# Feature-major halves after the first normalisation: transposing DMAs instead of TensorE transposes and a ScalarE eviction

## The chip, the cores and the metric

One core of one Trainium2 chip runs the whole program in one launch. The metric is the device time in microseconds, the median of repeated executions. Engines are named as in the profile: PE (TensorE), DVE (VectorE), ACT (ScalarE), POOL (GpSimd) and SP (SyncE, which here only issues DMAs).

## The reference

64 independent graphs of 128 nodes with 128 features, `x` of 64 x 128 x 128 f32 and an integer adjacency `adj` of 64 x 128 x 128. Four graph layers follow each other, each with a residual and a normalisation over the features:

```python
x = _layernorm(x + _L0_gnn_ref(x, adj, W, a))        # attention: softmax over neighbours, then weights @ (x W^T)
x = _layernorm(x + _L1_gnn_ref(x, adj, weight, ...)) # three GRU layers on summed messages
x = _layernorm(x + _L2_gnn_ref(x, adj, W, a))        # attention again, with elu
x = _layernorm(x + _L3_gnn_ref(x, adj, a0..a3, b))   # sigmoid edge weights by kind
```

The change lies behind the first normalisation, at the hand-over from the first attention to the GRU layers.

## The kernel before, in words

The 64 graphs are 16 groups `g` of four, a group being one tile of 128 nodes (partitions) by 4 x 128 features. Groups are worked on in 8 pairs (halves u = 0, 1 of a pair). All engines run their own loops and meet only at semaphores. `X[:, g]` is the state node-major in f32. The GRU layers need it three ways: `NP[:, g]`, two f16 halves (high and low part, 2 x 512 columns), node-major; `TP[:, g]`, the same two halves feature-major (transposed 128 x 128 block by block); and `HT[:, g]`, their sum feature-major in f32.

The first attention stage is a software pipeline over pairs. In its round i every engine works on pair i and on the pairs behind it, in an order written out by hand:

- PE (`attention`, L373): scores of pair i (L381 to L387), transposes of the weights of pair i-1 (L394), then for pair i-3 the sixteen f16 transposes of NP into a PSUM bank per group (L407), the product with the neighbours of pair i-1 (L420), and `Wh` of pair i (L429). All matrix products appear as L319.
- ACT (`attention`, L648): scaled scores of pair i (L656), weights of pair i-1 (L662), for pair i-3 the copy of the transposed halves from PSUM to TP (L672, in the profile L612, 128 x 1024 f16), exponentials of pair i (L686), the high half of pair i-2 into NP (L693, also L612), `Wh` of pair i (L699).
- DVE (`attention`, L955): L962 and L966 for the scores of pair i, L969, L972, then the normalisation of pair i-2 (`ln_norm`, L902, eight pieces of 128 x 128, which waits for `rstd`), the residual sum of pair i-1 (L986, in the profile L862) and its statistics (L872 and the small ones behind it, the last raising `agg`).
- POOL (`first_round`, L1198): for pair i-3 the sum of the two halves of TP into HT (L1203), for pair i-2 the low half into NP (L1208, which waits for ACT's high half and raises `xl`), for pair i-1 the power and `rstd` (`ln_rstd`, L1189 and L1193).
- SP (L288): waits for `norm` of a group and stores the new state to `X[:, g]` (L293).

After the eight rounds the pipeline drains in three more. Between them PE, ACT and DVE work the first two rounds of the GRU stage (`gru_0`, `gru_1`; on POOL one, `gru_round(0)` with L1218 and L1221, ahead of its last L1203). PE's last drain round is the transposes of the last pair; behind it PE waits until TP is complete for all groups (L515) and enters the long GRU loop (`gru_pipelined`).

Of the kernel before, what the change touches and what calls it, by code (L numbers as in the profile page):

```python
# [1 line left out]

# [4 lines left out]
F16 = mybir.dt.float16  # L20
# [7 lines left out]
P = 128  # L28
B = 64
GB = 4  # L30
NG = B // GB
# [25 lines left out]
def graph_kernel(nc, x, adj, W0, a0, wl, w_ih, w_hh, b_ih, b_hh, W2, a2, k0, k1, k2, k3, bias3, out):  # L57
    with ExitStack() as ctx:
# [6 lines left out]
        def sems(stage, names):  # L65
            return {n: sem(f"{stage}_{n}") for n in names.split()}
# [62 lines left out]
        def b4(ap):  # L129
            return ap.rearrange("p (b n) -> p b n", b=GB)  # L130
# [41 lines left out]
        def slot_sems(name):  # L172
            return [[sem(f"{name}{h}{u}") for u in range(2)] for h in range(2)]

        s_adj = slot_sems("s_adj")
        s_x = slot_sems("s_x")
        s_out = slot_sems("s_out")
        NSMALL = 14
        TAIL = " y bn part mean agg pw rstd norm tr"
        I = sems("in", "a1 z0 z2 cat kt kev xs tr xth xtl")  # L180
        G0 = sems("g0", "e wh pt pv small leaky gmx nmx exp ptev whev rden xh xl tev ht" + TAIL)
        GR = sems("gr", "kq q rg zg hn gi tr r z qh ql hh hl t1 t2 n d zd h nev")
        L1 = sems("l1", "sum xth xtl shift z2f ztf" + TAIL)
        G2 = sems("g2", "e wh pt pv small leaky gmx nmx exp ptev whev rden ht ru neg eu relu res" + TAIL)
# [5 lines left out]
        def credit(eng, S, names):  # L190
            for n in names.split():
                eng.sem_inc(S[n], CREDIT)
# [68 lines left out]
        def gru_first(body):  # L261

            return [lambda j=j: body(j, lambda k: k <= j, False) for j in range(2)]

        block = ctx.enter_context(nc.Block())


        @block.sync
        def _(eng):
            for S in (G0, L1, G2, L3):  # L270
                for h in range(2):
                    for u in range(2):
                        eng.sem_inc(S["xc"][h][u], 16)
            xg = x.rearrange("(g b) n d -> g n b d", b=GB)
            ag = adj.rearrange("(g b) n m -> g n b m", b=GB)
            og = out.rearrange("(g b) n d -> g n b d", b=GB)
            with eng.Fori(0, PAIRS // 2) as i:
                for h in range(2):
                    for u in range(2):
                        g = i * 4 + (2 * h + u)  # L280

                        eng.wait_ge(I["a1"], at(g, 4))
                        eng.wait_ge(I["z2"], at(g, 4))
                        eng.wait_ge(I["cat"], at(g, 4))
                        eng.dma_start(b4(ADJ[h][u]).bitcast(I32), ag[g]).then_inc(s_adj[h][u], 16)
                        eng.wait_ge(I["xs"], at(g, 4))
                        eng.dma_start(X[:, g], xg[g]).then_inc(s_x[h][u], 16)
            for S in (G0, G2):  # L288
                with eng.Fori(0, PAIRS) as i:
                    for u in range(2):  # L290
                        g = i * 2 + u
                        eng.wait_ge(S["norm"], at(g))
                        eng.dma_start(X[:, g], b4(XS[0][u])).then_inc(S["xc"][0][u], 16)  # L293
                if S is G0:
                    with eng.Fori(0, PAIRS // 2) as i:
                        for h in range(2):
                            for u in range(2):
                                g = i * 4 + (2 * h + u)
                                eng.wait_ge(L1["norm"], at(g))
                                eng.dma_start(X[:, g], b4(second_new(h, u))).then_inc(L1["xc"][h][u], 16)  # L300
            with eng.Fori(0, PAIRS // 2) as i:
                for h in range(2):
                    for u in range(2):
                        g = i * 4 + (2 * h + u)
                        eng.wait_ge(L3["norm"], at(g))
                        eng.dma_start(og[g], b4(ln_slots(L3, h)[0][u])).then_inc(s_out[h][u], 16)
            for S in (L1, L3):
                for h in range(2):
                    for u in range(2):
                        eng.wait_ge(S["xc"][h][u], HALF_DONE)  # L310
            for S in (G0, G2):
                for u in range(2):
                    eng.wait_ge(S["xc"][0][u], DONE)
# [3 lines left out]
        def _(eng):  # L317
# [12 lines left out]
                return last  # L330

            credit(eng, I, "kt tr")
            credit(eng, G0, "e wh pt pv tr")
            credit(eng, GR, "q rg zg hn gi tr")
            credit(eng, L1, "sum tr")
            credit(eng, G2, "e wh pt pv tr")
# [33 lines left out]

            def attention(S, G, masked, evacuated, first):  # L373
                lag = 3 if first else 4

                def round_(i, live):
# [11 lines left out]
                    if live(1):  # L388
                        for u in range(2):
# [3 lines left out]
                            for b in range(GB):  # L393
                                last = eng.transpose(PS[:, 4 + u, cols(b)], WK[:, 6 + u, cols(b)], idf[:])  # L394
                            last.then_inc(S["pt"], 1)
                    if live(lag):
                        for u in range(2):
                            g = (i - lag) * 2 + u

                            eng.wait_ge(S["whev"], at(g, 2 - 2 * lag) if live(1) else ALL)  # L400
                            eng.wait_ge(S[evacuated], at(g, 2))
                            if first:
                                eng.wait_ge(S["xl"], at(g))
                                bank = PS[:, 2 + u, :].bitcast(F16)
                                for s in range(2):
                                    for b in range(GB):
                                        last = eng.transpose(bank[:, s * GW + b * P:s * GW + (b + 1) * P],  # L407
                                                             NP[:, g, s, cols(b)], idh[:])
                            else:
                                eng.wait_ge(S["norm"], at(g))  # L410
                                last = x_transpose(XS[0][u], 2 + u)
                            last.then_inc(S["tr"], 1)
                    if live(1):
                        for u in range(2):
                            g = (i - 1) * 2 + u
# [6 lines left out]
                    if live(0):  # L422
                        for u in range(2):
                            g = i * 2 + u
                            eng.wait_ge(S["whev"], at(g, 2))
                            if live(lag):
                                eng.wait_ge(S[evacuated], at(g, 2 * lag))
                            for b in range(GB):
                                last = pair_product(PS[:, 2 + u, cols(b)], TP[:, g, 0, cols(b)], TP[:, g, 1, cols(b)],  # L429
                                                    WR[:, G, 0, :], WR[:, G, 1, :])  # L430
                            last.then_inc(S["wh"], 1)
# [69 lines left out]

            def gru_1():
                eng.wait_ge(G0["y"], ALL)
                eng.wait_ge(G0["tev"], at(3))
                gru_first(gru_round)[1]()

            def gru_0():
# [3 lines left out]
            eng.wait_ge(I["z0"], ALL)  # L511
            eng.wait_ge(I["kev"], ALL)
            eng.wait_ge(I["xtl"], ALL)
            pipelined(eng, PAIRS, 3, attention(G0, 0, Z0, "tev", True), (gru_0, gru_1))
            eng.wait_ge(G0["tev"], ALL)  # L515
            gru_pipelined(eng, gru_round, norm_step)

            eng.wait_ge(L1["z2f"], ALL)
# [2 lines left out]
            eng.wait_ge(GR["kq"], ALL)  # L521
            mm(PS[:, 7, 0:NG], ones[:], ksum[:]).then_inc(s_ksum, 1)

            third_round = attention(G2, 1, lambda g: NP[:, g, 0, :], "ht", False)
            filled(eng, PAIRS, 4, third_round)


# [63 lines left out]
        def _(eng):  # L591
# [9 lines left out]
            for dst, src in small:  # L601
                eng.dma_start(dst, src, allow_slow_non_contiguous=True).then_inc(s_w, 16)
            credit(eng, I, "cat xth z0")
            credit(eng, G0, "small exp ptev whev xh tev")
            credit(eng, GR, "r z qh hh n kq")
            credit(eng, L1, "xth ztf norm")
            credit(eng, G2, "small exp ptev ru eu ht")
# [40 lines left out]
            def attention(S, first):  # L648
                def round_(i, live):
# [13 lines left out]
                    if not first and live(4):  # L663
                        for u in range(2):
                            g = (i - 4) * 2 + u
                            eng.wait_ge(S["tr"], at(g))
                            copy(HT[:, g, :], PS[:, 2 + u, :]).then_inc(S["ht"], 1)
                    if first and live(3):
                        for u in range(2):
                            g = (i - 3) * 2 + u  # L670
                            eng.wait_ge(S["tr"], at(g))
                            copy(TP[:, g].rearrange("p s n -> p (s n)"), PS[:, 2 + u, :].bitcast(F16)).then_inc(S["tev"], 1)  # L672
                    if not first and live(2):
                        for u in range(2):
                            g = (i - 2) * 2 + u
# [479 lines left out]
        def _(eng):  # L1155
# [39 lines left out]
                    eng.wait_ge(S["rstd"], at(p))  # L1195
                    tt(shift[:, h, :], mean[:, h, :], nrstd[:, h, :], ALU.mult).then_inc(S["shift"], 1)

            def first_round(i, live):  # L1198
                if live(3):
                    for u in range(2):  # L1200
                        g = (i - 3) * 2 + u
                        eng.wait_ge(G0["tev"], at(g))
                        tt(HT[:, g, :], TP[:, g, 0, :], TP[:, g, 1, :], ALU.add).then_inc(G0["ht"], 1)  # L1203
                if live(2):
                    for u in range(2):
                        g = (i - 2) * 2 + u
                        eng.wait_ge(G0["xh"], at(g))
                        tt(NP[:, g, 1, :], XS[0][u], NP[:, g, 0, :], ALU.subtract).then_inc(G0["xl"], 1)  # L1208
                if live(1):
                    ln_rstd(G0, i - 1, 0)  # L1210
# [9 lines left out]
                    eng.wait_ge(GR["z"], at(t))  # L1220
                    tt(WK[:, 10 + u, :], WK[:, 10 + u, :], WK[:, 4 + u, :], ALU.mult).then_inc(GR["zd"], 1)  # L1221

            pipelined(eng, PAIRS, 3, first_round, (lambda: None, lambda: gru_round(0)))
            with eng.Fori(1, LAST_ROUND - 1) as j:
                gru_round(j)

# [66 lines left out]
```

## Time and profile before

| | us |
|---|---|
| median of 3 runs | 640.77 (640.5 to 641.17) |
| span of the profiled execution, which is also its own time here | 640.9 |
| first attention stage with its drain | about 57 to 172 |
| GRU loop on PE | from 172 |

The page gives each engine's busy time over the whole span; the windows give it by stretch. Timelines list instructions in order of time, with the idle time before them and what ended it in square brackets; neighbouring instructions of a kind are merged (x8 is eight of them, the second number the time from the first's start to the last's end). The chain of waits is followed back from the last instruction of the program.

### The profile page before, as it was taken

The numbers are of one execution on the slowest core, as the hardware profiler recorded it, in microseconds if no ns is written. First come the engines' busy times: TensorE is split into PE (matmuls) and PEld (weight loads), VectorE is DVE, ScalarE is ACT, GpSimd is POOL, SyncE is SP. The second block draws the span as 40 slices with busy tenths as digits, with TensorE's granted clock in tenths as the row PEclk, the third lists the DMA queues.
The fourth block names the chain that finished last, engine by engine and source line by source line (L and its number), as shares of the span: only waits on it lengthen the run. The fifth ranks groups of instructions, "written<-read, shape, count | busy, mean of one in ns | idle before, by whom it ended". The sixth has DMA issues, their size and how long they took to land.

```text
span 640.9 us, 14100 instructions
## 1 busy us (share of the span) xinstructions
PE 486.0 (76%) x3595; PEld 332.8 (52%) x3595; DVE 521.0 (81%) x1231; ACT 426.1 (66%) x988; POOL 312.3 (49%) x304
## 2 busy tenths in 40 slices
PE   2577899965699999999997798843787776348652
PEld 1355687753355555555554454422566666337542
DVE  0795599989489989989899999994359888997882
ACT  2574788783577777655665788866387777635774
POOL 1130146566545556555565555562024564565672
PEclk9755898987899999999999999995699888668996
DMA  6490011111000000000000010111000001101223
GB/s 165 142 267 2 1 51 50 44 57 38 28 2 0 0 0 0 3 0 0 0 0 1 18 50 33 43 40 49 34 1 35 34 33 47 53 33 55 78 78 89
DMA packets 35851, 26.48 MB, mean 41 GB/s; under 512 B 3552, under 2 KB 29664, under 8 KB 35808
## 3 DMA queue, kind: packets, MB, share of 16 engines
q1 hardware_dynamic: 32256, 25.17, 12.3%
q10 hardware_dynamic: 3552, 0.79, 0.6%
q8 instruction: 20, 0.33, 0.2%
q14 instruction: 23, 0.19, 0.1%
HBM read 9.18 MB, written 4.19 MB: 21 GB/s over the span
## 4 chain that ended last, share of the span: by engine, by line
DVE 31%; PE 31%; issue 11%; ACT 9%; POOL 5%; DVEq 1%; ACTq 0%; POOLq 0%
PE PS L319 28%; DVE WK L902 7%; DVE WK L862 4%; DVE stats L872 4%; POOL ipow L1189 3%; PE PS L481 2%; DVE gmx L966 2%; ACT WK L805 2%; ACT WK L612 2%; PE PS L329 1%; ACT WK L686 1%; ACT TP L612 1%; DVE mdif L878 1%; DVE stats L1064 1%; DVE WK L1031 1%
## 5 line engine op out<-in xcount | busy, mean ns | idle before, releaser
L319 PE MATMUL PS<-TP,HW 128*128 (+1 forms) x432 | 119.5, 386 | 3.7 <-issue 1.9
L319 PE MATMUL PS<-WK,CW 128*128 128x512 f16 x432 | 118.8, 385 | 0.0
L1218 POOL TENSOR_TENSOR WK<-HT,WK 128x512 f32<-128x512 f32 x48 | 61.1, 1273 | 110.9 <-ACT WK L749 110.9
L1189 POOL TENSOR_TENSOR ipow<-pvar,half 128x8 f32<-128x8 f32 x32 | 55.9, 1746 | 96.1 <-DVE pvar L862 96.0
L612 ACT ACTIVATE WK<-PS 128x512 f32<-128x512 f32 (+1 forms) x144 | 78.0, 596 | 18.1 <-PE PS L319 18.1
L1221 POOL TENSOR_TENSOR WK<-WK 128x512 f32<-128x512 f32 x48 | 73.7, 1535 | 3.8
L319 PEld LDWEIGHTS PS<-WK,CW 128*128 128x128 f16 (+1 forms) x432 | 42.9, 99 | 52.9 <-issue 3.4
L329 PE MATMUL PS<-idf,WK 128*128 128x128 f32 x192 | 40.3, 356 | 39.2 <-DVE TP L1072 26.7
L749 ACT ACTIVATE WK<-WK,bcol 128x512 f32<-128x512 f32 x48 | 34.5, 718 | 47.8 <-DVE WK L1031 47.8
L319 PEld LDWEIGHTS PS<-TP,HW 128*128 128x128 f16 x432 | 41.0, 99 | 41.9 <-issue 6.8
L902 DVE TENSOR_SCALAR WK<-WK,mean,rstd 128x128 f32<-128x128 f32 x128 | 57.6, 519 | 5.0 <-POOL rstd L1193 2.9
L1048 DVE TENSOR_TENSOR TP<-HT,TP (+1 forms) x48 | 53.4, 1112 | 9.6 <-ACT TP L612 8.9
L686 ACT ACTIVATE WK<-WK,nmx 128x128 f32<-128x128 f32 x128 | 49.4, 388 | 17.0 <-DVE nmx L972 17.0
L319 PE MATMUL PS<-WK 128*128 128x128 f32 x256 | 40.2, 322 | 19.9 <-ACT WK L612 19.9
L329 PEld LDWEIGHTS PS<-idf,WK 128*128 128x128 f32 x192 | 28.8, 183 | 48.1 <-issue 37.5
L319 PEld LDWEIGHTS PS<-WK 128*128 128x128 f32 x256 | 36.9, 229 | 22.5 <-ACT WK L612 22.4
L612 ACT ACTIVATE TP<-PS 128x512 f32 (+3 forms) x48 | 33.8, 736 | 21.5 <-PE PS L329 20.8
L862 DVE SCALAR_TENSOR_TENSOR WK<-PS,bhn,WK 128x512 f32<-128x512 f32 x48 | 35.5, 739 | 5.9 <-ACT WK L732 2.9
L872 DVE BATCH_NORM_STATS2 stats<-WK 128x6 f32<-128x128 f32 x192 | 39.2, 274 | 0.0
L1023 DVE TENSOR_TENSOR WK<-PS,WK 128x512 f16<-128x512 f32 x48 | 32.6, 680 | 7.7 <-ACT WK L612 7.7
L319 PE MATMUL PS<-A,NP 128*128 (+1 forms) x384 | 33.4, 225 | 6.7 <-ACT TP L612 4.5
L962 DVE TENSOR_TENSOR WK<-PS,WK 128x512 f32<-128x512 f32 x32 | 20.8, 683 | 20.7 <-ACT WK L612 20.0
(119 smaller groups left out, 1142.9 us busy)
## 6 DMA issues: line engine op xcount, KB each, us to landing
X<-WK SPq DMA_DIRECT2D x48, 256.0 KB, 2.3
WK<-in_adj_dram SPq DMA_DIRECT2D x16, 256.0 KB, 4.3
X<-in_x_dram SPq DMA_DIRECT2D x16, 256.0 KB, 4.6
out_dram<-WK SPq DMA_DIRECT2D x16, 256.0 KB, 2.3
NP<-in_L_gnn_w_ih_dram ACTq DMA_DIRECT2D x1, 192.0 KB, 2.8
NP<-in_L_gnn_w_hh_dram ACTq DMA_DIRECT2D x1, 192.0 KB, 2.9
NP<-in_L_gnn_weight_dram ACTq DMA_DIRECT2D x1, 192.0 KB, 3.0
NP<-in_L_gnn_W_dram ACTq DMA_DIRECT2D x2, 64.0 KB, 1.9
```

Source lines behind the costliest of these rows:

```text
L319: return eng.matmul(o, lhsT, rhs, start=start, stop=stop, skip_group_check=True)
L329: last = eng.transpose(PS[:, bank, cols(b)], slot[:, cols(b)], idf[:])
L612: return eng.activation(o, i, ACT.Copy, scale=scale)
L686: last = eng.activation(WK[:, 6 + u, cols(b)], WK[:, 4 + u, cols(b)], ACT.Exp, bias=nmx[:, k:k + 1], scale=1.0 / WS, accum_out=den[:, k:k ...
L749: eng.activation(WK[:, 6 + u, :], WK[:, 8 + u, :], ACT.Tanh, bias=bcol[:, 2:3], scale=1.0 / WS).then_inc(GR["n"], 1)
L862: return eng.scalar_tensor_tensor(out=o, in0=a, scalar=s, in1=b, op0=op0, op1=op1)
L872: last = eng.bn_stats(stats[:, h, u * GB + b, :], ln_slots(S, h)[1][u][:, cols(b)])
L902: last = eng.tensor_scalar(XS[0][u][:, cols(b)], Y[0][u][:, cols(b)], mean[:, 0, k:k + 1], rstd[:, 0, k:k + 1], ALU.subtract, ALU.mult)
L1048: tt(TP[:, g, 1, :], HT[:, g, :], TP[:, g, 0, :], ALU.subtract).then_inc(GR["hl"], 1)
L1189: tt(ipow[:, h, :], pvar[:, h, :], half[:], ALU.pow).then_inc(S["pw"], 1)
L1218: tt(WK[:, 10 + u, :], HT[:, g, :], WK[:, 6 + u, :], ALU.subtract).then_inc(GR["d"], 1)
L1221: tt(WK[:, 10 + u, :], WK[:, 10 + u, :], WK[:, 4 + u, :], ALU.mult).then_inc(GR["zd"], 1)
```

## The change

PE's sixteen transposes per pair (L407) and ACT's copy to TP (L672) are gone. In their place SP issues one `dma_start_transpose` per group, from `NP[:, g]` (128 x 1024 f16) to `TP[:, g]`. It waits for `xl` of its group and stands in SP's queue behind the store of group g + 2; the last two follow at the end. The semaphore `tev` is replaced by four semaphores `s_tp[h][u]`, which the DMAs raise. POOL's L1203 and PE's entry into the GRU loop wait for these. SP's loop and POOL's loop over the rounds are written out anew, so that the waits can name them; the order of POOL's work is the same.

```diff
+        def node_transpose(eng, g):
+            h, u = g // 2 % 2, g % 2
+            if g >= 4:
+                eng.wait_ge(s_tp[h][u], g // 4 * 16)
+            eng.wait_ge(G0["xl"], at(g))
+            eng.dma_start_transpose(TP[:, g].rearrange("p s (b n) -> p (s b) n", b=GB),
+                                    NP[:, g].rearrange("p s n -> p (s n)")).then_inc(s_tp[h][u], 16)
...
             for S in (G0, G2):
-                with eng.Fori(0, PAIRS) as i:
-                    for u in range(2):
-                        g = i * 2 + u
+                if S is G0:
+                    for g in range(NG):
+                        h, u = g // 2 % 2, g % 2
                         eng.wait_ge(S["norm"], at(g))
                         eng.dma_start(X[:, g], b4(XS[0][u])).then_inc(S["xc"][0][u], 16)
+                        if g >= 2:
+                            node_transpose(eng, g - 2)
+                    for g in range(NG - 2, NG):
+                        node_transpose(eng, g)
...
-                    if live(lag):
+                    if not first and live(lag):
                         for u in range(2):
                             g = (i - lag) * 2 + u
...
-                            if first:
-                                eng.wait_ge(S["xl"], at(g))
-                                bank = PS[:, 2 + u, :].bitcast(F16)
-                                for s in range(2):
-                                    for b in range(GB):
-                                        last = eng.transpose(bank[:, s * GW + b * P:s * GW + (b + 1) * P],
-                                                             NP[:, g, s, cols(b)], idh[:])
...
             def gru_1():
                 eng.wait_ge(G0["y"], ALL)
-                eng.wait_ge(G0["tev"], at(3))
+                for u in range(2):
+                    eng.wait_ge(s_tp[0][u], 16)
...
-            eng.wait_ge(G0["tev"], ALL)
+            for h in range(2):
+                for u in range(2):
+                    eng.wait_ge(s_tp[h][u], NG // 4 * 16)
...
-                    if first and live(3):
-                        for u in range(2):
-                            g = (i - 3) * 2 + u
-                            eng.wait_ge(S["tr"], at(g))
-                            copy(TP[:, g].rearrange("p s n -> p (s n)"), PS[:, 2 + u, :].bitcast(F16)).then_inc(S["tev"], 1)
...
-            def first_round(i, live):
+            def first_round(i, h, live):
                 if live(3):
                     for u in range(2):
                         g = (i - 3) * 2 + u
-                        eng.wait_ge(G0["tev"], at(g))
+                        eng.wait_ge(s_tp[1 - h][u], (i - 3 - (1 - h)) * 8 + 16)
                         tt(HT[:, g, :], TP[:, g, 0, :], TP[:, g, 1, :], ALU.add).then_inc(G0["ht"], 1)
```

## Rows read from the trace of the kernel before

**Rows 1.** The page: busy us (share of the span) xinstructions.
```profile
PE 486.0 (76%) x3595; PEld 332.8 (52%) x3595; DVE 521.0 (81%) x1231; ACT 426.1 (66%) x988; POOL 312.3 (49%) x304
```

**Rows 2.** Windows: busy us (xinstructions) of each engine, granted clock, DMA share, GB/s.
```profile
core 0: us, PE busy (x) PEld busy (x) DVE busy (x) ACT busy (x) POOL busy (x), PEclk, DMA share, GB/s
83.00:96.00 13.00, 12.96 (x155) 10.87 (x152) 12.90 (x46) 12.03 (x42) 6.37 (x7) 1.00 0.17 62
96.00:109.00 13.00, 11.83 (x104) 9.81 (x102) 12.77 (x47) 10.96 (x31) 8.27 (x8) 0.87 0.17 63
122.00:135.00 13.00, 11.48 (x123) 9.56 (x123) 12.86 (x42) 9.50 (x27) 8.32 (x9) 1.00 0.11 40
...
190.00:340.00 150.00, 148.32 (x1032) 82.94 (x1029) 135.57 (x182) 101.39 (x179) 86.11 (x60) 1.00 0.00 0
```

**Rows 3.** Chain of waits, 150 to 181 us: start, us, what.
```profile
156.01 4.73 DVE WK L902 x8
...
169.75 1.84 ACT TP L612 x2
171.59 0.63 issue
172.22 1.37 PE PS L319 x8
```

**Rows 4.** Timeline of DVE: start us, us, instruction, idle before.
```profile
82.08 0.17 DVE L972 TENSOR_SCALAR nmx<-gmx 128x8 f32<-128x8 f32 x1
82.19 2.14 DVE L902 TENSOR_SCALAR WK<-WK,mean,rstd 128x128 f32<-128x128 f32 x8
...
91.44 0.72 DVE L972 TENSOR_SCALAR nmx<-gmx 128x8 f32<-128x8 f32 x1
92.07 3.05 DVE L902 TENSOR_SCALAR WK<-WK,mean,rstd 128x128 f32<-128x128 f32 x8
...
144.71 4.71 DVE L902 TENSOR_SCALAR WK<-WK,mean,rstd 128x128 f32<-128x128 f32 x8 [1.89 <-POOL rstd L1193]
```

**Rows 5.** Timeline of POOL.
```profile
101.40 0.20 POOL L1193 TENSOR_TENSOR rstd<-ipow,rootp 128x8 f32<-128x8 f32 x1
101.82 2.26 POOL L1203 TENSOR_TENSOR HT<-TP  x2 [0.23 <-issue]
107.09 2.29 POOL L1208 TENSOR_TENSOR NP<-WK,NP 128x512 f32 x2 [3.00 <-ACT NP L612]
...
142.69 1.65 POOL L1189 TENSOR_TENSOR ipow<-pvar,half 128x8 f32<-128x8 f32 x1 [1.28 <-DVE pvar L862]
...
164.81 1.27 POOL L1218 TENSOR_TENSOR WK<-HT,WK 128x512 f32<-128x512 f32 x1 [2.20 <-ACT WK L749]
```

**Rows 6.** Timeline of PE and ACT around the removed work.
```profile
97.27 1.10 PE L407 MATMUL PS<-idh,NP 128*128 128x128 f16 x8 [0.97 <-POOL NP L1208]
...
99.19 1.94 ACT L612 ACTIVATE TP<-PS 128x1024 f16 x2
...
103.17 0.40 ACT L686 ACTIVATE WK<-WK,nmx 128x128 f32<-128x128 f32 x1 [2.04 <-DVE nmx L972]
...
106.27 1.13 ACT L612 ACTIVATE NP<-WK 128x512 f32 x2
...
166.67 1.06 PE L407 MATMUL PS<-idh,NP 128*128 128x128 f16 x16
```

**Rows 7.** SP's queue: timeline, then tile X from 60 to 180 us (issue ns min/median/max).
```profile
83.43 77.91 SPq L293 DMA_DIRECT2D X<-WK  x16
...
L293 SPq DMA_DIRECT2D X<-WK x16: 487/487/577, 83.4 to 160.9; - x16
...
DMA to landing us min/median/max: 2.3/2.3/3.3
```

**Rows 8.** DMA queues of the page: packets, MB, share of 16 engines.
```profile
q1 hardware_dynamic: 32256, 25.17, 12.3%
q10 hardware_dynamic: 3552, 0.79, 0.6%
```

**Rows 9.** Timeline of PE, the same products at two granted clocks.
```profile
74.17 2.25 PE L319 MATMUL PS<-WR,TP 128*128 128x128 f16 x24
...
82.56 1.50 PE L319 MATMUL PS<-WR,TP 128*128 128x128 f16 x24
...
99.58 3.65 PE L319 MATMUL PS<-WK 128*128 128x128 f32 x16
...
110.71 2.02 PE L319 MATMUL PS<-WK 128*128 128x128 f32 x16
```

More of the change, by code:

```diff
@@ L177, in graph_kernel @@
         s_out = slot_sems("s_out")
+        s_tp = slot_sems("s_tp")
         NSMALL = 14
@@ L180, in graph_kernel @@
         I = sems("in", "a1 z0 z2 cat kt kev xs tr xth xtl")
-        G0 = sems("g0", "e wh pt pv small leaky gmx nmx exp ptev whev rden xh xl tev ht" + TAIL)
+        G0 = sems("g0", "e wh pt pv small leaky gmx nmx exp ptev whev rden xh xl ht" + TAIL)
         GR = sems("gr", "kq q rg zg hn gi tr r z qh ql hh hl t1 t2 n d zd h nev")
@@ L288, in _ @@
             for S in (G0, G2):
-                with eng.Fori(0, PAIRS) as i:
-                    for u in range(2):
-                        g = i * 2 + u
+                if S is G0:
+                    for g in range(NG):
+                        h, u = g // 2 % 2, g % 2
                         eng.wait_ge(S["norm"], at(g))
                         eng.dma_start(X[:, g], b4(XS[0][u])).then_inc(S["xc"][0][u], 16)
+                        if g >= 2:
+                            node_transpose(eng, g - 2)
+                    for g in range(NG - 2, NG):
+                        node_transpose(eng, g)
+                else:
+                    with eng.Fori(0, PAIRS) as i:
+                        for u in range(2):
+                            g = i * 2 + u
+                            eng.wait_ge(S["norm"], at(g))
+                            eng.dma_start(X[:, g], b4(XS[0][u])).then_inc(S["xc"][0][u], 16)
                 if S is G0:
@@ L332, in _ @@
             credit(eng, I, "kt tr")
-            credit(eng, G0, "e wh pt pv tr")
+            credit(eng, G0, "e wh pt pv")
             credit(eng, GR, "q rg zg hn gi tr")
@@ L369, in _, with attention @@
                     x_transpose(XS[0][u], 2 + u).then_inc(I["tr"], 1)
-            def attention(S, G, masked, evacuated, first):
+            def attention(S, G, masked, first):
                 lag = 3 if first else 4
@@ L400, in round_ @@
                             eng.wait_ge(S["whev"], at(g, 2 - 2 * lag) if live(1) else ALL)
-                            eng.wait_ge(S[evacuated], at(g, 2))
-                            if first:
-                                eng.wait_ge(S["xl"], at(g))
-                                bank = PS[:, 2 + u, :].bitcast(F16)
-                                for s in range(2):
-                                    for b in range(GB):
-                                        last = eng.transpose(bank[:, s * GW + b * P:s * GW + (b + 1) * P],
-                                                             NP[:, g, s, cols(b)], idh[:])
[L409 to L412, printed above, removed]
+                            eng.wait_ge(S["ht"], at(g, 2))
+                            eng.wait_ge(S["norm"], at(g))
+                            x_transpose(XS[0][u], 2 + u).then_inc(S["tr"], 1)
                     if live(1):
@@ L425, in round_ @@
                             eng.wait_ge(S["whev"], at(g, 2))
-                            if live(lag):
-                                eng.wait_ge(S[evacuated], at(g, 2 * lag))
+                            if not first and live(lag):
+                                eng.wait_ge(S["ht"], at(g, 2 * lag))
                             for b in range(GB):
@@ L513, in _ @@
             eng.wait_ge(I["xtl"], ALL)
-            pipelined(eng, PAIRS, 3, attention(G0, 0, Z0, "tev", True), (gru_0, gru_1))
-            eng.wait_ge(G0["tev"], ALL)
+            pipelined(eng, PAIRS, 3, attention(G0, 0, Z0, True), (gru_0, gru_1))
+            for h in range(2):
+                for u in range(2):
+                    eng.wait_ge(s_tp[h][u], NG // 4 * 16)
             gru_pipelined(eng, gru_round, norm_step)
@@ L522, in _ @@
             mm(PS[:, 7, 0:NG], ones[:], ksum[:]).then_inc(s_ksum, 1)
-            third_round = attention(G2, 1, lambda g: NP[:, g, 0, :], "ht", False)
+            third_round = attention(G2, 1, lambda g: NP[:, g, 0, :], False)
             filled(eng, PAIRS, 4, third_round)
@@ L603, in _ @@
             credit(eng, I, "cat xth z0")
-            credit(eng, G0, "small exp ptev whev xh tev")
+            credit(eng, G0, "small exp ptev whev xh")
             credit(eng, GR, "r z qh hh n kq")
@@ L1221, in gru_round @@
                     tt(WK[:, 10 + u, :], WK[:, 10 + u, :], WK[:, 4 + u, :], ALU.mult).then_inc(GR["zd"], 1)
-            pipelined(eng, PAIRS, 3, first_round, (lambda: None, lambda: gru_round(0)))
+            for i in range(4):
+                first_round(i, i % 2, lambda k: k <= i)
+            with eng.Fori(2, PAIRS // 2) as i:
+                for h in range(2):
+                    first_round(i * 2 + h, h, lambda k: True)
+            for i in range(PAIRS, PAIRS + 3):
+                first_round(i, i % 2, lambda k: i - k < PAIRS)
+                if i == PAIRS + 1:
+                    gru_round(0)
             with eng.Fori(1, LAST_ROUND - 1) as j:
```

## The prediction

> **What bounds the kernel now.** I read the page's busy times first: no engine is busy all the time, DVE at 81% and PE at 76% come nearest [rows 1]. An average over stages decides nothing, so I went on to windows by stage [rows 2]. The stage that the change touches is the first attention stage, with its drain up to about 172 us. In its steady rounds DVE is busy 12.8 to 12.9 us of 13, PE and ACT 11 to 13, POOL half. From 190 to 340 us PE is busy 148.3 of 150: whatever moves PE's start into that stage moves the end one for one. The chain of waits shows the hand-over [rows 3]: the last normalisation (L902, from 156.01), the first GRU rounds on ACT, then the two copies into TP that the change removes (1.84 us), 0.63 us of issue, and PE starting its long run at 172.22.
>
> In a steady round the timeline of DVE and POOL [rows 4, 5] shows two things. L902's eight pieces take 2.14 us when POOL is idle and 3.05 when L1203 runs beside them, and the tiny L972 before them takes 0.72 instead of 0.17; in the drain, with L1203 and L1208 beside it, L902 takes 4.71. And POOL does, round by round, L1203 (pair i-3), L1208 (pair i-2), then the power and rstd (pair i-1) that the next L902 needs. Today L1203 starts right behind rstd, since its input was ready long before; nothing waits for it. From L902 of pair 1 (92.07) to that of pair 7 (156.01) are six rounds in 63.94 us, 10.66 each.
>
> **What is removed.** Per pair, sixteen f16 transposes on PE (two groups of 1.10 us) and two ACT copies (1.94 us) [rows 6]. In the steady rounds both lie beside DVE's work: ACT already waits 2.04 us for L972 there, and DVE does not wait for either. I cost this removal at nothing; its cover is DVE's round. If the cover went (a DVE round under 9.2 us) ACT and PE would still have the room just freed. Only in the last pair are they on the path: that is in the tail's sum below.
>
> **What is added.** Sixteen transposing DMAs on SP's queue, 256 KB each. SP issues the one of group g-2 behind the store of group g. The two of pair i-3 are therefore issued only after L902 of pair i-2, where the old copy was done before that L902 began. L1203 of pair i-3 now waits for them, and queued behind it on POOL are L1208 and the power/rstd of pair i-1. That closes a loop: L902, store, transposes, L1203, L1208, power, rstd, L902. Its length, from L902's start at 0:
> - the first four pieces end at 1.1, and SP issues the store at 1.24 (82.19 to 83.43) [rows 4, 7]; a DMA occupies SP's queue for 0.49, so the first transpose is issued at 1.73, the second store at 2.25 and the second transpose at 2.75 (the stores stay within 0.1 us of their old place, and L902 needs them only a round later);
> - a store lands 2.3 after its issue [rows 7]. Of this about 0.7 is engine time: a DMA share of 0.17 over 13 us is 2.2 us for 62 GB/s x 13 us = 0.81 MB, so 0.72 for 256 KB [rows 2]. The fixed part is 1.6;
> - with c the engine time of one transpose, the first starts moving at 1.73 + 1.6 = 3.3, and then come c, a store of 0.7 and c: the second lands at D = 4.0 + 2c, and never before 2.75 + 2.3 = 5.05;
> - from D: 1.15 for L1203 of the second half, 2.28 for both L1208 [rows 5], and 2.02 from the power's start to L902 (142.69 to 144.71) [rows 4, 5]. The period is D + 5.5. ACT's copies for L1208 end 4.5 after L902 began [rows 6], which is earlier than L1203 ends.
>
> **The price c.** No row shows a transposing DMA. Floor: a plain copy of the size, 0.7. The source is 128 rows of 1024 f16 that go in blocks of 128 columns, so 1024 pieces of 256 B. The queue with small packets took 0.6% of 16 engines' 640.9 us for 3552 packets, 17 ns each at 222 B; the main queue took 12.3% for 32256, 39 ns each at 780 B [rows 8]. Spread over 16 engines, 1024 pieces cost 1.1 us by the first and 2.5 us by the second. The packet size is nearest to the first, but no packet there was also spread over 128 partitions, so I take the middle, c = 1.8. Far upper end: each instruction goes out as eight blocks (128 x 128), each at the 0.49 us that SP's queue needs for a DMA, c = 3.9. A gain below the floor is excluded, as the bytes have to be moved.
>
> **The sum, c = 1.8.** D = 7.6, period 13.1, against 10.66: +2.45 in each of six rounds (L902 of pairs 2 to 7), +14.7. Inside this lies a gain that is thereby lost: L1203 no longer runs beside L902, so DVE alone could turn a round in 10.66 - 0.91 - 0.55 = 9.2.
> Tail, from L902 of pair 7: after D come L1203 and the first L1208, so the next transpose is issued at D + 2.4 and starts moving at D + 4.0; the last lands at D + 4.0 + 2c = 15.2. PE then starts at 15.3, against 172.22 - 156.01 = 16.2: -0.9. PE's own first GRU rounds end at 167.73, 11.7 after that L902 [rows 6], and move up by the 4.71 - 2.14 that L902 saves, so they do not decide. POOL's L1218 of the first GRU round now waits for L1208, at D + 3.4 = 11.0 instead of 8.8 (164.81), but the two halves then follow each other without the old wait, and the second ends about 0.5 later than before, when PE is not yet waiting for it.
> Sum +13.8. The profiled execution has a span of 640.9 us, 0.1 over the median of 640.77 (640.5 to 641.17), so the forecast is 640.9 + 13.8 = 654.7 in either. In general the sum is about 16c - 15: +2.5 at 1.1, +25 at 2.5, +47 at 3.9.
>
> **Rivals.**
> Faster: the transpose moves like a plain copy, c = 0.7 and D = 5.05. POOL's loop is then 10.55, a shade under today's (-0.7 over six rounds), and the tail decides: the last transpose lands at D + 5.8 = 10.9 instead of PE's 16.2, -5.3. Time 634.9. It decides for c under about 0.95. For it: the DMA engines have nothing else to do in this stage (share 0.11 to 0.17) and the removed copies are on the chain. Against it: eight times as many pieces as the store's 128. The Trainium skill (Advanced Engine Details and Errata, "X-Bar Transpose (TRN2)") says that transposing DMAs are as fast as regular ones; by that the time would be this rival's. Chance 0.22.
> No change: c near 0.95, loop loss and tail gain cancel, 640.9. Chance 0.05. That all is hidden behind DVE by itself is not possible, since the loop has no slack at D = 5.2.
> Much slower: the eight blocks of an instruction follow each other with a fixed part each. At 0.49 a block it is c = 3.9, 688; at the whole 1.6 a block c = 12.8, over 800. Against it: a store of 128 pieces pays its fixed part once. The Trainium skill (VectorE: DVE Perf Modes, "The three transpose paths") has 1309 ns for one 128 x 128 block by DMA beside 390 ns by TensorE, and advises TensorE where PSUM will do; eight such blocks one after another would be c = 10.5 and some 150 us more. Chance 0.08.
> Slower by the clock: with fewer transposes and longer rounds PE idles more and its granted clock falls to the lower level. One round already shows it: 3.65 us instead of 2.02 for the sixteen f32 products, and 2.25 instead of 1.50 in an early one [rows 9], 2.4 a round. On the path in all six rounds that is +14 on top, 669. Against it: PE's products would lie beside POOL's loop. Chance 0.06.
>
> **How the numbers follow.** The forecast (POOL's loop behind the transposes, c from 1.0 to 3.9) has 0.59 and gives 654.7. A measurement of this kernel can tell about 0.2%, 1.3 us. Faster has the first rival's 0.22, same 0.05, slower 0.59 + 0.08 + 0.06 = 0.73. The range goes from 633 (the faster rival, with 2 us for what its floor may be off) to 690 (c = 3.9); what it leaves out is nearly all in the third rival. The slower cases' own range is 643 to 690.
>
> **What would show it.** In the profile after: L1203 waits for the transposing DMA each round, and POOL's rstd becomes what releases L902; L902 starts lie 13 us apart; its eight pieces take about 2.1 us; L1203 starts 5 to 8 us behind L902; SP's issues of transposes and their time to landing give c directly (about 4 us to landing if c = 1.8, 2.5 to 3 if the first rival holds). PE starts its long run about 15 us after the last L902, and the stages behind keep their lengths. The forecast is wrong if L902 still starts at once behind L972, or if the SP queue is held for microseconds by one transpose, which would put the stores late as well.

## The result and the profile after

The changed kernel takes 651.06 us (650.26 to 651.52, 4 runs) against 640.97 (640.5 to 642.0, 4 runs) for the kernel before: a ratio of 1.0163, 95% interval 1.0146 to 1.018, so 10.1 us slower. The profiled execution took 650.26 with a span of 648.5; the profile before has a span of 640.9.

The page's list of DMA issues has the new row beside the old store: what is moved, queue, count, KB each (the transposes' row gives none), us from issue to landing. Its row of the main queue has packets, MB and the share of 16 engines, as in [rows 8].

```profile
q1 hardware_dynamic: 49152, 29.37, 16.1%
...
X<-WK SPq DMA_DIRECT2D x48, 256.0 KB, 2.3
...
TP<-NP SPq DMA_TRANSPOSE x16, 3.3
```

The windows of the same stretches as in [rows 2], same columns:

```profile
96.00:109.00 13.00, 8.41 (x84) 6.98 (x85) 10.75 (x37) 8.68 (x27) 6.64 (x7) 0.92 0.39 90
122.00:135.00 13.00, 9.37 (x86) 7.93 (x86) 10.38 (x40) 7.26 (x24) 6.34 (x6) 0.89 0.34 82
190.00:340.00 150.00, 148.31 (x1026) 82.72 (x1025) 135.31 (x181) 102.55 (x183) 86.65 (x61) 1.00 0.00 0
```

No engine is full in the attention rounds any more: DVE fell from 12.8 to between 10.4 and 10.8 of 13. The GRU stage is what it was. Who holds the rounds up is in the waits from 57 to 200 us (who waited for whom, us in total, times, longest):

```profile
POOL HT L1198 <- DMA TP<-NP: 45.3, 14, 5.6
...
DVE WK L897 <- POOL rstd L1188: 14.5, 5, 5.3
```

One round in the timelines of SP, POOL and DVE answers [rows 4, 5, 7] (L897 is the old L902, L1198 the old L1203, L1203 the old L1208, L1188 the old L1193):

```profile
91.90 1.41 SPq L258 DMA_TRANSPOSE TP<-NP  x1
93.36 0.58 SPq L289 DMA_DIRECT2D X<-WK  x1
93.98 1.38 SPq L258 DMA_TRANSPOSE TP<-NP  x1
```

```profile
95.32 1.15 POOL L1198 TENSOR_TENSOR HT<-TP 128x512 f32<-128x512 f16 x1 [5.63 <-DMA TP<-NP]
97.33 1.16 POOL L1198 TENSOR_TENSOR HT<-TP 128x512 f32<-128x512 f16 x1 [0.86 <-DMA TP<-NP]
98.44 2.27 POOL L1203 TENSOR_TENSOR NP<-WK,NP 128x512 f16<-128x512 f32 x2
100.67 1.65 POOL L1184 TENSOR_TENSOR ipow<-pvar,half 128x8 f32<-128x8 f32 x1
102.40 0.20 POOL L1188 TENSOR_TENSOR rstd<-ipow,rootp 128x8 f32<-128x8 f32 x1
```

```profile
90.22 2.14 DVE L897 TENSOR_SCALAR WK<-WK,mean,rstd 128x128 f32<-128x128 f32 x8
...
102.75 2.14 DVE L897 TENSOR_SCALAR WK<-WK,mean,rstd 128x128 f32<-128x128 f32 x8 [2.00 <-POOL rstd L1188]
```

Read it as a ring. L897 starts at 90.22; its first store and the first transpose of the pair before go out. The second transpose is issued only at 93.98, because the first held the queue for 1.41 us and the second store for 0.58, and it lands 3.3 later at 97.3. POOL sums, does the low halves and the power without a gap; L897 starts again at 102.75, released by rstd. The chain of waits runs through the same pieces, in the tail too:

```profile
167.89 3.31 DMA TP<-NP
171.20 0.07 issue
171.27 1.15 POOL HT L1198
172.42 2.16 issue
174.62 0.09 POOL HT L1198
174.71 1.02 issue
175.73 1.17 POOL NP L1203
176.96 1.23 SPq L258
178.28 3.08 DMA TP<-NP
181.36 0.83 issue
182.19 1.31 PE PS L325 x8
```

From 90.22 to L897 of the last pair at 166.16 are six rounds in 75.94 us, 12.66 each against 10.66. PE's long run starts 16.0 after that L897, against 16.2 [rows 3].

### The profile page after: what moved, and what is told of

Read it like the earlier page. It is cut to its first block, busy times and chain, and to the rows that moved or that the text cites. A ratio compares the mean times of both kernels' runs of the same rounds, so it can differ in the third digit from the quotient of the medians.

```text
span 648.5 us, 13689 instructions
## 1 busy us (share of the span) xinstructions
PE 481.7 (74%) x3467; PEld 330.3 (51%) x3467; DVE 513.9 (79%) x1231; ACT 411.8 (63%) x972; POOL 311.8 (48%) x304
## 3 DMA queue, kind: packets, MB, share of 16 engines
q1 hardware_dynamic: 49152, 29.37, 16.1%
## 4 chain that ended last, share of the span: by engine, by line
PE 31%; DVE 23%; issue 10%; POOL 9%; ACT 8%; DMA 4%; SPq 3%; DVEq 1%; POOLq 0%; ACTq 0%
PE PS L325 28%; DVE WK L897 5%; DMA TP<-NP 4%; POOL ipow L1184 4%; DVE WK L857 3%; DVE stats L867 3%; POOL NP L1203 2%; PE PS L478 2%; ACT WK L800 2%; PE PS L335 2%; SPq L258 1%; ACT WK L681 1%; ACT WK L612 1%; DVE stats L1059 1%; SPq L289 1%
## 5 line engine op out<-in xcount | busy, mean ns | idle before, releaser
L325 PE MATMUL PS<-TP,HW 128*128 (+1 forms) x432 | 120.9, 390 | 4.3 <-DVE WK L1018 2.1
L612 ACT ACTIVATE WK<-PS 128x512 f32<-128x512 f32 (+1 forms) x144 | 77.9, 598 | 13.1 <-PE PS L325 12.8
L325 PE MATMUL PS<-WK 128*128 128x128 f32 x256 | 43.4, 339 | 36.0 <-ACT WK L612 36.0
L897 DVE TENSOR_SCALAR WK<-WK,mean,rstd 128x128 f32<-128x128 f32 x128 | 48.8, 453 | 21.1 <-POOL rstd L1188 15.5
L325 PEld LDWEIGHTS PS<-WK 128*128 128x128 f32 x256 | 39.8, 245 | 39.9 <-ACT WK L612 39.9
L1198 POOL TENSOR_TENSOR HT<-TP 128x512 f32<-128x512 f16 (+1 forms) x16 | 18.4, 1152 | 45.3 <-DMA TP<-NP 45.3
L325 PEld LDWEIGHTS PS<-A,NP 128*128 (+1 forms) x384 | 27.4, 102 | 24.2 <-issue 20.1
L1031 DVE TENSOR_TENSOR HT<-WK 128x512 f32 (+1 forms) x48 | 33.8, 705 | 5.2 <-POOL WK L1216 5.1
```

Of the source, the lines that this page charges most:

```text
L325: return eng.matmul(o, lhsT, rhs, start=start, stop=stop, skip_group_check=True)
L612: return eng.activation(o, i, ACT.Copy, scale=scale)
L897: last = eng.tensor_scalar(XS[0][u][:, cols(b)], Y[0][u][:, cols(b)], mean[:, 0, k:k + 1], rstd[:, 0, k:k + 1], ALU.subtract, ALU.mult)
```

## The experiments

Each run stands beside runs of the kernel before on its own chip (medians 639.84 and 640.86 in the two sets); ratios are to those.

**Early issue.** Both transposes of a pair go out behind that pair's own stores, not behind the next pair's.

```diff
-                        if g >= 2:
-                            node_transpose(eng, g - 2)
-                    for g in range(NG - 2, NG):
-                        node_transpose(eng, g)
+                        if u:
+                            node_transpose(eng, g - 1)
+                            node_transpose(eng, g)
```

> Both transposes of a pair are issued right behind that pair's own stores, a round earlier than in the changed kernel. Theory (POOL's queue: L1198 stands ahead of L1203 and the power, and waits for transposes that were issued too late): they land before POOL comes to L1198, its wait of 5.4 + 0.9 us a round goes, L897 is released by DVE again, the period falls from 12.66 to 10.6 or less; the last transposes land about 4.5 us after the last low half instead of after two more POOL sums, so PE's long run starts near 168. Time 634 to 638. Rival (the transposes disturb the other engines wherever they run, by SBUF ports or by the DMA engines): rounds stay above 12, time 646 to 651.

Measured 634.68 (633.82 to 635.46), ratio 0.9912 (0.9888 to 0.9936): faster than both kernels, with the same sixteen DMAs. POOL in the same stretch:

```profile
99.69 1.65 POOL L1183 TENSOR_TENSOR ipow<-pvar,half 128x8 f32<-128x8 f32 x1 [1.43 <-DVE pvar L856]
101.42 0.20 POOL L1187 TENSOR_TENSOR rstd<-ipow,rootp 128x8 f32<-128x8 f32 x1
101.87 2.26 POOL L1197 TENSOR_TENSOR HT<-TP  x2 [0.25 <-DMA TP<-NP]
107.15 2.28 POOL L1202 TENSOR_TENSOR NP<-WK,NP 128x512 f32 x2 [3.02 <-ACT NP L611]
```

The sum stands behind rstd again and waits 0.25 us. The six rounds take 64.10 us (92.09 to 156.19), 10.68 each, and the transposes land in 3.2: they disturb nobody by running. The rival is out.

**No transposes.** The DMAs and the waits for them are gone, so TP keeps the input's halves: the run leaves out the change of layout and shows the removal of PE's and ACT's work by itself.

```diff
-                        if g >= 2:
-                            node_transpose(eng, g - 2)
-                    for g in range(NG - 2, NG):
-                        node_transpose(eng, g)
...
-                        eng.wait_ge(s_tp[1 - h][u], (i - 3 - (1 - h)) * 8 + 16)
```

> Leaves out the sixteen transposes and the waits for them, so TP keeps the input's halves; everything else as in the changed kernel. This is the removal alone. Theory: PE's transposes and ACT's copies lay beside DVE's work in the rounds, so the period is the old 10.66 or a few tenths less, and only the tail gains, with PE starting near 167 to 168 instead of 172.2: 635 to 637. Rival (PE's granted clock falls when its transposes are gone, and that is what costs): 645 or more. Second rival (the removal is worth much in every round): under 630.

Measured 634.98 (633.44 to 636.15), ratio 0.9913 (0.9885 to 0.994). The rounds take 63.88 us (91.51 to 155.39), 10.65 each, though ACT is busy 44.67 us from 83 to 160 instead of 58.26. The whole gain is in the tail, where PE enters the GRU rounds at 166.06. The windows of that stretch, before and then without transposes (columns as in [rows 2]):

```profile
83.00:160.00 77.00, 62.37 (x596) 50.02 (x593) 72.79 (x249) 58.26 (x160) 45.11 (x43) 0.91 0.13 49
```

```profile
83.00:160.00 77.00, 53.47 (x471) 42.84 (x469) 72.80 (x246) 44.67 (x142) 45.65 (x43) 0.84 0.14 52
```

The granted clock is 0.84 against 0.91 before, and it costs nothing in the rounds: the clock rival is out. As early issue equals this run, DMAs issued early enough are free here.

**Plain copies** in the place of the transposes (TP gets NP's halves untransposed, so the change of layout is left out).

```diff
-            eng.dma_start_transpose(TP[:, g].rearrange("p s (b n) -> p (s b) n", b=GB),
-                                    NP[:, g].rearrange("p s n -> p (s n)")).then_inc(s_tp[h][u], 16)
+            eng.dma_start(TP[:, g].rearrange("p s n -> p (s n)"), NP[:, g].rearrange("p s n -> p (s n)")).then_inc(s_tp[h][u], 16)
```

> The same sixteen DMAs in the same places, but plain copies of NP to TP (not transposed), so what differs is the price of transposing. Theory (issue of 0.5 instead of 1.3 us and landing in 2.3 instead of 3.3): the second lands near 5.1 us after L897 starts instead of 7.0, the period is 10.6 to 10.8, PE starts near 168; time 634 to 638. Rival (any DMA in this place costs the round, by its position alone): 648 to 651.

Measured 643.77 (640.36 to 644.74, 10 runs), ratio 1.0054 (1.0038 to 1.007): between theory and rival, and both are wrong as written. The copies are as cheap as supposed (queue 0.55, landing 2.4), and the second half's sum starts 5.68 after L896 in the round below. But the six rounds take 11.82 each (91.26 to 162.19), not 10.7. One round in the timeline of DVE, and of POOL beside it:

```profile
114.98 2.14 DVE L896 TENSOR_SCALAR WK<-WK,mean,rstd 128x128 f32<-128x128 f32 x8 [0.60 <-POOL rstd L1187]
...
120.78 1.07 DVE L872 TENSOR_TENSOR mdif<-stats 128x8 f32<-128x8 f32 x1
121.77 0.16 DVE L873 TENSOR_TENSOR msum<-stats 128x8 f32<-128x8 f32 x1
121.85 1.13 DVE L874 TENSOR_TENSOR sq<-stats 128x8 f32<-128x8 f32 x1
123.01 1.07 DVE L856 SCALAR_TENSOR_TENSOR mdif<-mdif 128x8 f32<-128x8 f32 x1
```

```profile
120.66 1.15 POOL L1197 TENSOR_TENSOR HT<-TP  x1 [0.21 <-DMA TP<-NP]
121.78 2.29 POOL L1202 TENSOR_TENSOR NP<-WK,NP 128x512 f32 x2
124.45 1.65 POOL L1183 TENSOR_TENSOR ipow<-pvar,half 128x8 f32<-128x8 f32 x1 [0.39 <-DVE pvar L856]
```

Three statistics of eight columns, 0.16 to 0.17 us each by themselves, take 1.07 to 1.13, each ending about when one of POOL's three instructions ends. POOL's work, moved by the DMA wait, now lies on them, and the power waits for them in turn. DVE stays as full as before (72.26 us of 77 against 72.79), and in the round shown its own stretched work ends last: the next L896 starts at 127.68, 1.3 us behind rstd, while in others it waits 0.60 for rstd. That these pieces are the whole of the extra 1.1 us a round is argued from the timeline; no run takes them away by themselves. So the late place costs something even with a cheap DMA. The other 7 us or so up to the changed kernel (1.0054 to 1.0163) are what transposing costs over copying.

**Sum last.** Only POOL's order is changed: the sum stands behind the power and rstd of its round; the transposes go out as late as in the changed kernel.

```diff
             def first_round(i, h, live):
-                if live(3):
-                    for u in range(2):
-                        ...
-                        tt(HT[:, g, :], TP[:, g, 0, :], TP[:, g, 1, :], ALU.add).then_inc(G0["ht"], 1)
...
                 if live(1):
                     ln_rstd(G0, i - 1, 0)
+                if live(3):
+                    for u in range(2):
+                        ...
+                        tt(HT[:, g, :], TP[:, g, 0, :], TP[:, g, 1, :], ALU.add).then_inc(G0["ht"], 1)
```

> Only POOL's order is changed: L1198 stands behind the low half and the power of its round; the transposes are issued as late as in the changed kernel. Theory (POOL's queue order): the wait is no longer ahead of rstd, so the period is the old 10.66 with the sum beside L897 again (3.05 us instead of 2.14), and the tail gains about 4: 635 to 639. Rival (the late issue on SP is the cause, whatever POOL's order): stays at 649 to 651.

Measured 636.11 (633.82 to 636.22), ratio 0.9939 (0.9916 to 0.9961). POOL's sum now stands behind rstd, and the transposes hold SP's queue as long as before (issue ns min/median/max):

```profile
99.27 0.20 POOL L1188 TENSOR_TENSOR rstd<-ipow,rootp 128x8 f32<-128x8 f32 x1
99.43 2.26 POOL L1205 TENSOR_TENSOR HT<-TP 128x512 f32<-128x512 f16 x2
```

```profile
L258 SPq DMA_TRANSPOSE TP<-NP x16: 1281/1318/1973, 92.3 to 161.8; - x16
...
DMA to landing us min/median/max: 3.2/3.3/4.7
```

The six rounds take 10.51 each (90.64 to 153.67) and PE enters at 165.87. With the transposes as late and as dear as before, a changed order on POOL alone takes the loss away. The cause is therefore the pair of both, a wait for a late DMA ahead of other work on an in-order engine, and mending either one is enough.

**Sum in the GRU rounds, transposes early.** POOL's sum leaves the attention stage and is done pair by pair, a GRU round ahead of its use.

```diff
+            def ht_sum(p):
+                for u in range(2):
+                    g = p * 2 + u
+                    eng.wait_ge(s_tp[p % 2][u], p // 2 * 16 + 16)
+                    tt(HT[:, g, :], TP[:, g, 0, :], TP[:, g, 1, :], ALU.add).then_inc(G0["ht"], 1)
...
+            ht_sum(1)
+            for j in range(1, PAIRS):
+                gru_round(j, True)
+                if j + 1 < PAIRS:
+                    ht_sum(j + 1)
```

> Both transposes behind their own pair's stores, as in the early-issue run, and POOL's sum of the halves into HT taken out of the attention rounds: it is done pair by pair in POOL's GRU rounds, one round ahead of its use. Theory (what bounds the rounds is now DVE with POOL's sum beside L897 and the small L967): L897 takes 2.14 instead of 3.05 in every round and 4.71 falls in the drain, period 9.3 to 9.6 instead of 10.66, PE's long run starts near 160 to 162; in the GRU stage PE is the bound and POOL has room: 625 to 629. Rival (the sum beside DVE's two-input work in the GRU stage takes back what it gave): 633 to 640.

Measured 631.87 (630.59 to 632.75), ratio 0.9857 (0.9821 to 0.9893): the lowest time of all versions, though its interval touches that of early issue. In the timeline of DVE the pieces are short up to the drain:

```profile
91.75 2.14 DVE L896 TENSOR_SCALAR WK<-WK,mean,rstd 128x128 f32<-128x128 f32 x8
101.54 2.14 DVE L896 TENSOR_SCALAR WK<-WK,mean,rstd 128x128 f32<-128x128 f32 x8
...
149.63 4.72 DVE L896 TENSOR_SCALAR WK<-WK,mean,rstd 128x128 f32<-128x128 f32 x8 [0.89 <-issue]
```

The six rounds take 9.65 each (91.75 to 149.63; forecast 9.3 to 9.6) and PE enters at 160.30, as forecast. But the total misses 625 to 629, because some is given back: from PE's entry to the first product behind the GRU stage it is 284.6 us (160.30 to 444.94), against 282.9 in the kernel before (172.22 to 455.12) and 281.8 with early issue (166.90 to 448.65). The next run, which also has the sum there, needs 285.6 (165.79 to 451.43); the eight profiles without it lie between 280.5 and 283.3. The L1030 adds on DVE take 735 ns each from 190 to 400 us instead of 683 with early issue. Of 6.6 us won against early issue, 2.9 are lost there.

**The same with the kernel before** (TensorE transposes and ScalarE copies kept, only the sum moved, by the same edit with the old semaphore).

```diff
-                    eng.wait_ge(s_tp[p % 2][u], p // 2 * 16 + 16)
+                    eng.wait_ge(G0["tev"], at(g))
```

> The kernel before, with only POOL's sum moved into the GRU rounds: TensorE transposes and ScalarE copies as they were. Shows how much of the run beside it is the sum's place and how much the DMAs. Theory: rounds as there, 9.4 to 9.8 (ACT's and PE's extra work still lies beside DVE's), but the last copies to TP stay on the path into PE's long run: 629 to 634, 4 or 5 more than the version with DMAs. Rival (once DVE's round is short, ACT or PE with the old work is the bound): period 10.2 or more, 636 or more.

Measured 634.98 (633.79 to 637.39), ratio 0.9902 (0.9867 to 0.9937), a little above the theory's range. The rounds are 9.65 here too (91.69 to 149.57), so PE's and ACT's old work is still hidden. PE enters at 165.79 behind the last copies to TP, its timeline saying so:

```profile
165.79 1.37 PE L319 MATMUL PS<-A,NP 128*128 x8 [4.49 <-ACT TP L612]
```

So what the DMAs are worth in this kernel is the tail: 5.5 us at PE's entry, and 3 between the medians of these two runs.

**Halves.** The changed kernel with each transpose given out as two of 512 columns.

```diff
-            eng.dma_start_transpose(TP[:, g].rearrange("p s (b n) -> p (s b) n", b=GB),
-                                    NP[:, g].rearrange("p s n -> p (s n)")).then_inc(s_tp[h][u], 16)
+            for s in range(2):
+                eng.dma_start_transpose(TP[:, g, s].rearrange("p (b n) -> p b n", b=GB), NP[:, g, s, :]).then_inc(s_tp[h][u], 16)
```

> The changed kernel with each transpose given out as two of half the size (512 columns each): same bytes and place, twice the instructions, a dose of the suspected cost. Theory (an instruction holds SP's queue for about 0.45 us plus 0.85 by size, and the second landing decides the round): 0.9 on the queue each, second landing about 0.9 us later than 7.0, period 13.5, time 656 to 660. Rival (only bytes count): 650 to 652. Rival (each instruction costs its full 1.3): second landing 2.6 later, 668 to 674.

Measured 665.06 (664.95 to 665.88), ratio 1.0382 (1.0347 to 1.0417). The theory's price is wrong and the second rival's is right, though the time lies just below its 668 to 674. SP's queue, tile TP (issue ns min/median/max):

```profile
L259 SPq DMA_TRANSPOSE TP<-NP x32: 1190/1267/2142, 92.6 to 193.2; - x32
...
DMA to landing us min/median/max: 2.4/2.5/4.2
```

Half the columns hold the queue as long as all of them, 1.27 us. The second sum of a round starts 9.1 us behind L897 (114.30 against 105.22) instead of 7.3 (110.06 against 102.75): two more issues of 1.27 ahead of the last landing, less the 0.8 by which a half lands sooner. That 0.8 is what the second rival left out. The six rounds take 14.39 each (90.93 to 177.25), 1.7 more than with whole ones. Twice as many issues make the loss grow in the rounds, as POOL's ring demands.

**One transpose for a pair**, in the early-issue version.

```diff
-                            node_transpose(eng, g - 1)
-                            node_transpose(eng, g)
...
+                            eng.wait_ge(G0["xl"], at(g))
+                            eng.dma_start_transpose(TP[:, g - 1:g + 1].rearrange("p a s (b n) -> p (a s b) n", b=GB),
+                                                    NP[:, g - 1:g + 1].rearrange("p a s n -> p (a s n)")).then_inc(s_tp[h][1], 16)
```

> The early-issue version with one transpose for both groups of a pair (2048 columns), for the price by size: theory, SP's queue is held 2.1 to 2.2 us and it lands about 4.2 to 4.5 after its issue, against 1.3 and 3.2 for one group; nothing waits for it but the very last, so the time is that of the early-issue run, 634 to 636. Rival (something besides the last waits for it): 637 or more.

Measured 638.29 (635.82 to 639.14, 10 runs), ratio 0.9959 (0.9943 to 0.9974): 3 us above early issue, the rival's side (637 or more). From the view of tile TP, how long POOL's sum waited for the DMA (us, times), and the time to landing:

```profile
  DMA TP<-NP: 9.2, 6
...
DMA to landing us min/median/max: 4.2/4.3/6.0
```

It waits for the second low half (issued at 97.97, against 97.18 for the first of the two) and lands 4.3 later, so POOL's sum comes to wait for it after all, 9.2 us over six waits, and lies longer beside L897 (3.84 us in two of the rounds). It holds the queue for 1.85 on the median, less than the 2.1 to 2.2 expected.

## Why the prediction was right, and where its sizes were off

**The direction and the mechanism held.** The step on which the sum rested, that POOL's sum would wait for transposes issued a round late and that the low halves and the power queue behind it, is what the waits and the chain show, and early issue and the changed order each undo it alone. L897 does take 2.14, its starts lie 12.66 apart (13.1 forecast), and the GRU stage kept its length.

**The terms.** Forecast +13.8, measured +10.1. Rounds: +14.7 forecast, +12.0 found. Tail: -0.9 forecast, -0.2 found. And L897 of pair 1, where the forecast starts to count, came 1.85 earlier: 0.5 of that is the first round without POOL's sum in it (9.37 instead of 9.88, 80.85 to 90.22 against 82.19 to 92.07), which the forecast left out; the other 1.3 is there already at L897 of pair 0, ahead of the first transpose. The experiments' profiles place that one anywhere from 81.1 to 82.4 and this one lies just outside, at 80.85; I take it for scatter between executions, which no run shows. Together 12.0 - 0.2 - 1.85 = +10.0, and PE enters at 182.19 instead of 172.22. If the 1.3 is scatter, the change itself makes about +11.3 at PE's entry, and it is by luck that +10.0 there fits the medians. The GRU stage keeps its length (283.2 us from 182.19 to 465.37, against 282.9), but what lies behind it, which the change does not touch, takes 183.1 in this profile and 185.8 in the one before (183.7 to 185.4 in the experiments'), so that the two spans differ by 7.6 and not by 10. No run shows why. The forecast also took the span of 640.9 for a time; 650.26 for a span of 648.5 shows that a time is some 1.8 longer. The medians' 10.1 does not rest on either.

**The landing time D** was 7.05 instead of 7.6, out of two errors that partly cancel. The queue time of a transpose was taken from the store's row, 0.49, and is 1.3: the second transpose is issued 3.76 behind L897 instead of 2.75. From there it lands in 3.3 and not in the 4.85 of the forecast, which had it stand behind the first one on the DMA engines. The engine time c was set to 1.8 as the middle between two packet prices. The windows from 83 to 160 us have a DMA share of 0.36 after, 0.24 with plain copies and 0.13 before (columns as in [rows 2]; the kernel after, then plain copies):

```profile
83.00:160.00 77.00, 49.85 (x439) 42.41 (x437) 61.14 (x230) 44.06 (x137) 36.97 (x35) 0.81 0.36 89
```

```profile
83.00:160.00 77.00, 48.20 (x454) 40.38 (x451) 72.26 (x237) 44.33 (x143) 40.62 (x38) 0.84 0.24 89
```

0.23 of 77 us is 17.7 us more. The window holds 15 stores before and 13 after, so the twelve transposes in it took 17.7 + 2 x 0.7 = 19.1 us, c = 1.6; for plain copies, with 14 stores, the same sum gives 0.76, as the store's rows did. The queue rows agree: 16.1% of 16 engines' 648.5 us less 12.3% of 16 x 640.9 is 409 us, 1.6 us of all engines for each of sixteen transposes. They also show the pieces: 49152 - 32256 = 16896 packets more, 1056 a transpose, which are the forecast's 1024 and 32 more, at 24 ns each. With the store's fixed 1.6, c = 1.6 makes 3.2 to landing, and 3.3 is what the row says. In the forecast's own sum 0.2 less of c takes 2.4 us off the rounds, most of the 2.7 by which they came out shorter. So the term c was mis-sized, 1.8 for 1.6, and the step that failed is the one that let a transpose hold SP's queue no longer than a copy: it is this issue time that spaces the two landings, as the halves show.

**The tail** came out 0.7 worse, and not on the way to the last landing: that came 15.2 us behind L897 (166.16 to 181.36), as forecast, again by errors that cancel (the second transpose of pair 6 took 4.6 to land, 169.95 to 174.6, and the last one was issued 1.3 behind its neighbour, but D was shorter and c smaller). What was missing is the step from the landing to PE's start: forecast 0.1, found 0.83. The chain before already had 0.63 of issue in that place [rows 3].

**The rivals.** That a transpose moves like a plain copy is refuted: 1.3 against 0.55 on the queue, 3.3 against 2.4 to landing. The sentence of the Trainium skill (Advanced Engine Details and Errata, "X-Bar Transpose (TRN2)") that transposing DMAs are as fast as regular ones does not hold at this size: 1.6 us of engine time for 256 KB against 0.76. Even then the kernel would not have been faster: plain copies gave 1.0054, since the forecast for that rival left out what POOL's shifted work does to DVE's statistics (rounds of 11.82 instead of 10.55). Eight blocks in a row with a fixed part each is refuted by the same rows; the 1309 ns for one 128 x 128 block of the Trainium skill (VectorE: DVE Perf Modes, "The three transpose paths") do not add up over the blocks of one instruction, as four blocks land in 2.5 us, eight in 3.3 and sixteen in 4.3. The clock rival is refuted by the run without transposes: the stretch's clock was lower and the rounds the same. PE's and ACT's removed work was rightly costed at nothing in the rounds, and at the tail only. The round that DVE alone could turn was put at 9.2; the two runs without the sum in the rounds have 9.65.

## What to carry to other kernels

A step moved to a DMA takes its latency to wherever its result is awaited: before the move, look at what is queued behind that wait on an in-order engine, and issue the DMA a stage earlier or put the wait last. Here one of the two turns a loss of 10 us into a gain of 4 to 6. Work on an engine that is not the bound can still set the round when it stretches the work of the one that is: moving POOL's sum to a stage where POOL and DVE have room was worth as much as the DMAs.

## What the runs showed of the hardware

- A DMA transpose of f16 from SBUF to SBUF holds SP's queue 1.27 us for 128 x 512, 1.3 for 128 x 1024 and 1.85 for 128 x 2048, and lands 2.5, 3.3 and 4.3 after its issue. Splitting one saves nothing on the queue. A plain copy of 128 x 1024: 0.55 and 2.4.
- POOL's two-input f32 and f16 work stretches DVE's even at eight columns: 1.07 to 1.13 us instead of 0.16 to 0.17, and 3.05 instead of 2.14 for the eight pieces of the normalisation. The small ones end when the POOL instruction beside them does: in the timelines above the three end at 121.85, 122.98 and 124.08, and POOL's instructions at 121.81, about 122.9 and 124.07. The Trainium skill (Advanced Engine Details and Errata, "GPSIMD Details") says that POOL shares a read and a write interface with DVE, in conflict with DVE's two-port modes and its work on two SBUF inputs. On the two inputs the traces agree: the stretched statistics read two from SBUF, while the residual sum, which reads PSUM and SBUF, takes 2.15 in the kernel before (95.04) with POOL's low halves beside it from 95.98, and 2.15 to 2.17 without. In which mode the normalisation's pieces run no trace shows.
